# Second top layer of a recommendation tower with samples on partitions, its relu and the third layer in one VectorE instruction

## The chip, the cores and the metric

One Trainium2 chip, one program on 8 cores; each core computes 64 of the 512 samples, and the cores exchange nothing. The metric is the device time of the slowest core in microseconds (us). Before the change it is 157.21 us, the median of three runs (157.07 to 157.3).

## The reference, cut to what matters

```
e = stack([tbl_f[ids[:, f]] for f in range(32)], axis=1)   # 512 x 32 x 64, gathered rows
z = CIN(e, L0_W1, L0_b1, L0_W2, L0_b2)                     # two layers of pairwise products, summed over d: 512 x 192
h = concat([z, dense_ctx], axis=1)                         # 512 x 208
h = max(h @ W_top1 + b_top1, 0)                            # 512 x 512
h = max(h @ W_top2 + b_top2, 0)                            # 512 x 256
y = h @ W_top3                                             # 512 x 1
```

All of it is fp32. The biases of the top layers are b_top1 (drawn around zero, as b_top2 is) and b_top2; the third layer has none. The change touches the last two lines alone.

## The kernel before, in words

A core's 64 samples go in 8 units of 8 samples (U = 8), 512 columns each (8 samples by 64 values of d). GpSimd gathers the table rows by indirect DMA, SyncE's queue (SP) stores them to an HBM scratch and loads them back in the shifted copies that the products need. VectorE (DVE) makes the products of two CIN layers, ScalarE (ACT) rounds parts of them, VectorE and GpSimd form the rests, and TensorE (PE) contracts them with the weights in PSUM. Every engine has one queue, written out by hand in its own block of the program; semaphores connect the blocks. The unit loops run until line 865 on TensorE.

After the last unit the 64 samples come together in the top layers ("the tail"). There, hidden features lie on partitions and the 64 samples in the columns:

- First top layer (lines 867 to 878): four blocks of 128 hidden features. Each block takes two matmuls, one with z1 (line 873; z1 holds the first CIN layer's sums and the context) and one with z2 (line 878; the second CIN layer's sums). The first four are issued ahead of the wait for z2; z2's last sums come from VectorE: relu of the last unit (line 573), sum over d (line 575, helper at 457). The result is in banks 4 to 7.
- Its relu with bias goes block by block, even blocks on VectorE (line 578, helper 470), odd ones on ScalarE (line 739), into t1.
- Second top layer (lines 879 to 885): two blocks of 128 features, four matmuls each, weights wt2, moving operand t1[:, k] (64 columns), into banks 0 and 1. Relu with bias: block 0 on VectorE (line 580), block 1 on ScalarE (line 741).
- Third layer (lines 886 to 889): two matmuls with one column of W_top3 as weights give y as one row of 64; VectorE copies it out of PSUM (line 582), and SP stores it (line 382), from one partition, 64 numbers in a row.

SP loads wt1 and wt2 after the last unit's shifted copies (lines 375 and 376, semaphore s_head), then the copies of x1 for the last unit (line 377), then the context into z1 (line 380). The biases and W_top3 stand in consts_sb, which ScalarE's queue loads at the start (line 666). In the trace an fp32 matmul is two PE instructions and two weight loads (PEld).

Of the kernel before, what the change touches and what calls it, by code (L numbers as in the profile page):

```python
# [5 lines left out]
ALU = mybir.AluOpType  # L6
ACT = mybir.ActivationFunctionType
# [7 lines left out]
P = 128  # L15
CORES = 8
BATCH, F, D = 512, 32, 64
B = BATCH // CORES
N = 512
UB = N // D  # L20
U = B // UB
# [72 lines left out]
SLOTS = 2  # L94
# [3 lines left out]

PICK_SHIFTED = P
PICK = P + P + Q * Q * (B_ARR - 1)  # L100
MASK, MINUS, BIAS, BT, WT3 = 0, 4, 6, 8, 14
CONSTS = 16
CTX = 16
N1, N2 = 512, 256
HEAD_LOADS = 2


def build(nc, ids, table, pick, spread, w1ab, w1x, consts, w2, wt1, wt2, ctxT, out):

    rows = nc.dram_tensor("rows", (U, 2 * F, N), F32, kind="Internal").ap()  # L110

# [13 lines left out]
    with ctx:  # L125
        def sb(name, shape, dt=F32):
            return ctx.enter_context(nc.sbuf_tensor(name, shape, dt))

        def sem(name):
            return ctx.enter_context(nc.semaphore(name))  # L130
# [7 lines left out]
        x_sides = sb("x_sides", [P, 2, N])  # L138
# [4 lines left out]
        feat_x = sb("feat_x", [P, N])  # L143
# [10 lines left out]
        consts_sb = sb("consts_sb", [P, CONSTS])  # L154
# [4 lines left out]
        b1_sb, b2_sb = consts_sb[:, BIAS:BIAS + 1], consts_sb[:, BIAS + 1:BIAS + 2]  # L159
        wt1_sb = sb("wt1_sb", [P, 2, N1])  # L160
        wt2_sb = sb("wt2_sb", [P, N1 // P, N2])
        bt_sb, wt3_sb = consts_sb[:, BT:BT + (N1 + N2) // P], consts_sb[:, WT3:WT3 + N2 // P]
        z1, z2 = sb("z1", [P, B]), sb("z2", [P, B])
        t1 = sb("t1", [P, N1 // P, B])
        t2 = sb("t2", [P, N2 // P, B])
        y_sb = sb("y_sb", [1, B])
        warm = sb("warm", [P, 1])
        zeros = sb("zeros", [P, 2 * P])
        pick_raw = sb("pick_raw", [P, PICK], F16)
# [9 lines left out]
        banks = ctx.enter_context(nc.psum_tensor("banks", [P, 8, N], F32))  # L179
# [2 lines left out]
        first_roll, far_bank = banks[:, 2:2 + T1], banks[:, 7]  # L182
        first_far = far_bank[0:XK]
        last_roll = banks[:, 6:8]
        top1_ps, top2_ps = banks[:, 4:8, 0:B], banks[:, 0:2, 0:B]
        y_ps = banks[0:1, 2 + U % SLOTS, 0:B]

        s_ids, s_idx = sem("s_ids"), sem("s_idx")
        s_gather0 = [sem(f"s_gather0_{n}") for n in range(NG)]
# [17 lines left out]
        s_mult1, s_mult2 = sem("s_mult1"), sem("s_mult2")  # L207
        s_x1, s_z1, s_z1_dve, s_x2, s_z2 = sem("s_x1"), sem("s_z1"), sem("s_z1_dve"), sem("s_x2"), sem("s_z2")
        s_top1, s_t1_act, s_t1_dve = sem("s_top1"), sem("s_t1_act"), sem("s_t1_dve")
        s_top2, s_t2_act, s_t2_dve = sem("s_top2"), sem("s_t2_act"), sem("s_t2_dve")  # L210
        s_y_ps, s_y, s_out = sem("s_y_ps"), sem("s_y"), sem("s_out")


        def made1(unit, n):
# [85 lines left out]
        @block.sync  # L300
        def _(sp):
            def store(u):
                sp.wait_ge(s_gather[u], 16 * NG)
                sp.dma_start(store_dst(u), gathered[:, u].unsqueeze(1).to_broadcast([P, 2, NG * D])).then_inc(s_store[u], 16)

            def load_same(u):
                if u >= SLOTS:
                    last = u - SLOTS
                    if last == 0:
                        sp.wait_ge(s_pair1, made1(last, T1 // GROUP - 1))  # L310
                        sp.wait_ge(s_far, far(0))
                    else:
                        sp.wait_ge(s_same_ps, last)
                sp.dma_start(same[:, u % SLOTS], same_src(u)).then_inc(s_same[u % SLOTS], 16)

            def load_roll(u, g):
                if u >= ROLL_SLOTS:
                    sp.wait_ge(s_pair2, pair2(u - ROLL_SLOTS, PAIRS2 - GROUPS + g))
                for j in range(g * GROUP, (g + 1) * GROUP):
                    sp.dma_start(roll[:, u % ROLL_SLOTS, j], roll_src(u, j)).then_inc(s_roll[u % ROLL_SLOTS][g], 16)  # L320

            def load_sides(u):
                if u >= 2:
                    sp.wait_ge(s_far, far(u - 2))
                c = u % 2
                for side in range(2):
                    sp.dma_start(x_sides[c * XK:(c + 1) * XK, side], side_src(u, side)).then_inc(s_sides[c], 16)

            def load_xa(u):
                sp.wait_ge(s_x1, u + 1)  # L330
                for i in range(A_ARR):
                    if u > SLOTS:
                        sp.wait_ge(s_xa_ps[i], u - SLOTS + 1)
                    src = x1[i:i + (HG - 1) * HSTEP + 1:HSTEP, u % SLOTS].unsqueeze(1).to_broadcast([HG, Q, N])
                    sp.dma_start(xa[:, u % SLOTS, i], src).then_inc(s_xa[u % SLOTS][i], 16)

            def load_layer1(u):
                sp.wait_ge(s_store[u], 16)
                load_same(u)
                load_roll(u, 0)  # L340
                load_roll(u, 1)
                if u % 2 == 0:
                    load_sides(u)
                    sp.wait_ge(s_store[u + 1], 16)
                    load_sides(u + 1)

            def load_layer2(u):
                load_roll(u, 2)
                load_roll(u, 3)

            sp.dma_start(ids_sb[:], ids).then_inc(s_ids, 16)
            sp.dma_start(pick_raw[:], pick).then_inc(s_pick, 16)
            sp.dma_start(w1ab_sb, w1ab).then_inc(s_w1, 16)
            sp.dma_start(w1x_sb, w1x).then_inc(s_w1x, 16)
            store(1)
            sp.wait_ge(s_store[1], 16)
            load_same(1)
            load_roll(1, 0)
            load_roll(1, 1)
            load_sides(1)  # L360
            store(2)
            store(3)
            load_layer1(2)
            load_layer2(1)
            store(4)
            store(5)
            for u in range(3, U):
                load_layer1(u)
                load_layer2(u - 1)
                load_xa(u - 1)  # L370
                if u == 3:
                    store(6)
                    store(7)
            load_layer2(U - 1)
            for dst, src in ((wt1_sb, wt1), (wt2_sb, wt2)):
                sp.dma_start(dst[:], src).then_inc(s_head, 16)
            load_xa(U - 1)
            sp.wait_ge(s_z1, U - SUMS_DVE)
            sp.wait_ge(s_z1_dve, SUMS_DVE)
            sp.dma_start(z1[0:(CTX - 1) * HSTEP + 1:HSTEP], ctxT).then_inc(s_ctx, 16)  # L380
            sp.wait_ge(s_y, 1)
            sp.dma_start(out.rearrange("b o -> o b"), y_sb[:]).then_inc(s_out, 16)
            sp.wait_ge(s_out, 16)

        @block.vector
        def _(dve):
# [82 lines left out]
            def relu(dst, src, bias):  # L469
                return nc.vector.tensor_scalar(dst, src, bias, 0.0, ALU.add, ALU.max)  # L470
# [5 lines left out]
                                               src[:, cols].unsqueeze(1).to_broadcast([P, Q, D]), mask, ALU.mult)  # L476

            nc.vector.memset(zeros[:], 0.0).then_inc(s_zeros, 1)  # L478
            dve.wait_ge(s_zeros, 1)
            nc.vector.tensor_copy(split_x[XK:].rearrange("p (s n) -> p s n", s=2), zeros[XK:].unsqueeze(1).to_broadcast([XK, 2, 2 * P])).then_inc(s_blank, 1)  # L480
            nc.vector.tensor_copy(w1x_split[XK:, 0], zeros[XK:, 0:P]).then_inc(s_blank, 1)
# [94 lines left out]
            for n in range(0, N1 // P, 2):  # L576
                dve.wait_ge(s_top1, n + 1)
                relu(t1[:, n], top1_ps[:, n], bt_sb[:, n:n + 1]).then_inc(s_t1_dve, 1)
            dve.wait_ge(s_top2, 1)
            relu(t2[:, 0], top2_ps[:, 0], bt_sb[:, N1 // P:N1 // P + 1]).then_inc(s_t2_dve, 1)  # L580
            dve.wait_ge(s_y_ps, 1)
            nc.vector.tensor_copy(y_sb[:], y_ps).then_inc(s_y, 1)

        @block.scalar
        def _(act):
# [151 lines left out]
            for n in range(1, N1 // P, 2):  # L737
                act.wait_ge(s_top1, n + 1)
                nc.scalar.activation(t1[:, n], top1_ps[:, n], ACT.Relu, bias=bt_sb[:, n:n + 1]).then_inc(s_t1_act, 1)
            act.wait_ge(s_top2, 2)  # L740
            nc.scalar.activation(t2[:, 1], top2_ps[:, 1], ACT.Relu,
                                 bias=bt_sb[:, N1 // P + 1:N1 // P + 2]).then_inc(s_t2_act, 1)

        @block.tensor
        def _(pe):
# [125 lines left out]
            for n in range(N1 // P):  # L871
                w = slice(n * P, (n + 1) * P)
                nc.tensor.matmul(top1_ps[:, n], wt1_sb[:, 0, w], z1[:], start=True, stop=False)
            pe.wait_ge(s_x2, U)
            pe.wait_ge(s_z2, 1)
            for n in range(N1 // P):
                w = slice(n * P, (n + 1) * P)
                nc.tensor.matmul(top1_ps[:, n], wt1_sb[:, 1, w], z2[:], start=False, stop=True).then_inc(s_top1, 1)
            for n in range(N2 // P):
                for k in range(N1 // P):  # L880
                    if n == 0:
                        pe.wait_ge(s_t1_act if k % 2 else s_t1_dve, k // 2 + 1)
                    last = nc.tensor.matmul(top2_ps[:, n], wt2_sb[:, k, n * P:(n + 1) * P], t1[:, k],  # L883
                                            start=k == 0, stop=k == N1 // P - 1)
                last.then_inc(s_top2, 1)
            for k in range(N2 // P):
                pe.wait_ge(s_t2_act if k % 2 else s_t2_dve, 1)
                last = nc.tensor.matmul(y_ps, wt3_sb[:, k:k + 1], t2[:, k], start=k == 0, stop=k == N2 // P - 1)
            last.then_inc(s_y_ps, 1)


# [66 lines left out]
```

## Time and profile before

| | us |
|---|---|
| median of three timed runs | 157.21 |
| the profiled run, slowest core as timed | 157.76 |
| span of its slowest core (3) | 155.9 |
| spans of all cores | 152.3 to 155.9 |
| TensorE busy in the span | 144.4 (93%) |
| VectorE busy | 125.0 (80%) |
| ScalarE busy | 110.8 (71%) |
| GpSimd busy | 124.5 (80%) |

The span runs from a core's first instruction to its last; the time of a run has some more around it. Busy time is the share in which an engine had an instruction in work; matmuls are pipelined and their ends are modelled. The chain of waits follows the work back from the last instruction, at each step to what released it. In the timeline, a row can merge several instructions of one kind, and square brackets give the idle time of the engine before the row and what ended it.

### The profile page before, as it was taken

To read this page: it belongs to the slowest core of one execution; us is meant where nothing else is said; L and a number is where in the kernel's file an instruction comes from. 1 tells how busy PE (TensorE), PEld (TensorE's weight loads), DVE (VectorE), ACT (ScalarE), POOL (GpSimd) and SP (SyncE) were. 2 spreads that over 40 slices of the span, in tenths; PEclk is the share of its full clock that TensorE was granted. 3 is DMA by queue.
4 is the path that set the end of the run, shared out by engine and by line. 5 is a ranking of instruction groups with operands and counts; after the bars stand their busy time and mean duration, and the time that the engine had idled before them with its cause. 6 is when DMAs were issued, how large, how long until landed. Compare 5 with 4: busy or idle time off the path is not lost.

```text
span 155.9 us, 2110 instructions; the slowest of 8 cores (152.3 to 155.9 us)
## 1 busy us (share of the span) xinstructions
PE 144.4 (93%) x512; PEld 93.5 (60%) x512; DVE 125.0 (80%) x135; ACT 110.8 (71%) x320; POOL 124.5 (80%) x102
## 2 busy tenths in 40 slices
PE   6869869499999999999999999999999999999974
PEld 5653523236646664667468756865687568776773
DVE  2179069999998759876999999889979991999751
ACT  3026174565466899589999987998999789889110
POOL 2765727495899499959899999999999999999100
PEclk9999999999999999999999999999999999999999
DMA  3676894739789379989706992878069403000000
GB/s 33 188 200 179 227 245 125 218 110 222 193 234 366 135 205 288 278 267 241 292 4 211 323 246 94 214 192 339 0 191 312 172 8 127 3 0 4 0 0 0
DMA packets 15822, 26.08 MB, mean 167 GB/s; under 512 B 2242, under 2 KB 4418, under 8 KB 15810
## 3 DMA queue, kind: packets, MB, share of 16 engines
q1 hardware_dynamic: 14722, 24.23, 51.7%
q0 software_dynamic: 512, 0.53, 2.7%
q10 hardware_dynamic: 576, 1.19, 2.5%
q8 instruction: 4, 0.07, 0.2%
q14 instruction: 8, 0.07, 0.2%
HBM read 21.87 MB, written 0.92 MB: 146 GB/s over the span
## 4 chain that ended last, share of the span: by engine, by line
PE 71%; DVE 10%; issue 9%; DMA 4%; ACT 3%; POOL 1%; DVEq 0%; ACTq 0%
PE banks L759 14%; PE banks L784 13%; PE banks L780 13%; PE banks L781 13%; PE banks L774 12%; DVE feat L441 4%; DMA gathered<-in_table,idx 3%; DVE feat L409 3%; DMA ids_sb<-in_ids 1%; PE banks L756 1%; PE banks L883 1%; ACT part L604 1%; PE banks L790 1%; ACT banks L645 1%; DVE w_rest L466 1%
## 5 line engine op out<-in xcount | busy, mean ns | idle before, releaser
L274 POOL TENSOR_TENSOR rest<-feat,part 128x512 fp32r<-128x512 f32 x80 | 107.6, 1381 | 9.8 <-ACT part L604 7.6
L441 DVE TENSOR_TENSOR feat<-banks,roll 128x1024 f32<-128x1024 f32 x64 | 75.2, 1214 | 12.4 <-ACT banks L624 7.2
L604 ACT ACTIVATE part<-feat 128x1024 fp32r<-128x1024 f32 (+1 forms) x62 | 55.5, 914 | 13.2 <-DVE feat L441 6.9
L780 PE MATMUL banks<-part,w_part 128*128 128x512 f32 x100 | 45.8, 458 | 2.7 <-ACT part L604 2.7
L784 PE MATMUL banks<-rest,w_part 128*128 128x512 f32 x100 | 39.8, 430 | 0.2 <-DVE rest L449 0.2
L781 PE MATMUL banks<-part,w_rest 128*128 128x512 f32 x100 | 39.5, 395 | 0.0
L645 ACT ACTIVATE banks<-banks,consts_sb 128x64 f32<-128x64 f32 x104 | 30.2, 302 | 0.0
L759 PE MATMUL banks<-feat,w_sb 128*128 128x512 f32 x64 | 29.2, 596 | 0.5 <-DVE feat L409 0.3
L774 PE MATMUL banks<-feat,w_whole 128*128 128x512 f32 x50 | 25.6, 594 | 1.6 <-DVE feat L441 1.6
L780 PEld LDWEIGHTS banks<-part,w_part 128*128 128x128 f32 x100 | 18.8, 188 | 11.2 <-ACT part L604 4.4
L784 PEld LDWEIGHTS banks<-rest,w_part 128*128 128x128 f32 x100 | 18.7, 188 | 8.6 <-issue 2.4
L645 ACT ACTIVATION_READ_ACCUMULATOR banks<-banks,consts_sb 128x1 f32 x104 | 23.3, 224 | 0.0
L781 PEld LDWEIGHTS banks<-part,w_rest 128*128 128x128 f32 x100 | 18.8, 188 | 7.3 <-issue 3.6
L264 POOL DMA_INDIRECT gathered<-in_table,idx x16 | 15.6, 974 | 8.0 <-issue 5.1
L759 PEld LDWEIGHTS banks<-feat,w_sb 128*128 128x128 f32 x64 | 11.9, 189 | 13.9 <-issue 12.1
L409 DVE TENSOR_TENSOR feat<-banks,roll 128x1024 f32<-128x1024 f32 x14 | 17.0, 1215 | 0.5 <-issue 0.5
L449 DVE TENSOR_TENSOR rest<-feat,part 128x512 fp32r<-128x512 f32 x20 | 16.7, 845 | 0.0
L774 PEld LDWEIGHTS banks<-feat,w_whole 128*128 128x128 f32 x50 | 9.4, 189 | 8.0 <-issue 6.7
L640 ACT ACTIVATE x<-banks,consts_sb 128x512 f32<-128x512 f32 x8 | 5.5, 690 | 7.8 <-PE banks L756 7.8
L624 ACT ACTIVATE banks<-xa 128x512 f32<-128x512 f32 x12 | 7.9, 655 | 0.0
L664 ACT ACTIVATE roll<-banks 128x1024 f32<-128x1024 f32 x4 | 4.1, 1024 | 4.3 <-PE banks L800 2.4
L794 PE MATMUL banks<-zeros 128*128 128x256 f32 x20 | 6.0, 466 | 1.2 <-DVE zeros L478 1.2
(63 smaller groups left out, 77.1 us busy)
## 6 DMA issues: line engine op xcount, KB each, us to landing
roll<-rows SPq DMA_DIRECT2D x56, 256.0 KB, 5.3
xa<-x SPq DMA_DIRECT2D x12, 256.0 KB, 2.5
same<-rows SPq DMA_DIRECT2D x7, 256.0 KB, 3.3
x_sides<-rows SPq DMA_DIRECT2D x14, 128.0 KB, 5.1
wt_sb<-in_wt SPq DMA_DIRECT2D x2, 512.0 KB, 6.5
rows<-gathered SPq DMA_DIRECT2D x7, 128.0 KB, 2.3
feat<-in_w ACTq DMA_DIRECT2D x1, 704.0 KB
feat<-in_w1ab SPq DMA_DIRECT2D x1, 512.0 KB
```

The costliest lines, as they stand in the source:

```text
L264: pool.indirect_dma_start(gathered[:, u, n * D:(n + 1) * D], None, table, bass.IndirectOffsetOnAxis(ap=idx[:, u * NG + n:u * NG + n + 1], ...
L274: nc.gpsimd.tensor_tensor(rest[:, k], feat2[:, q], part[:, k].bitcast(F32), ALU.subtract).then_inc(s_rest_pool, 1)
L409: nc.vector.tensor_tensor(feat1[:, tiles], x.unsqueeze(1).to_broadcast([P, GROUP, N]), shifted, ALU.mult).then_inc(s_pair1, 1)
L441: nc.vector.tensor_tensor(feat2[:, tiles], xa_ps[:, i].unsqueeze(1).to_broadcast([P, GROUP, N]), roll[:, u % ROLL_SLOTS, g * GROUP:(g + 1) ...
L449: nc.vector.tensor_tensor(rest[:, k], feat2[:, q], part[:, k].bitcast(F32), ALU.subtract).then_inc(s_rest_dve, 1)
L604: nc.scalar.activation(part[:, first:last + 1], feat2[:, tiles[0]:tiles[-1] + 1], ACT.Copy).then_inc(s_part, len(tiles))
L645: last = nc.scalar.activation(dst[:, cols], src[:, cols], ACT.Relu, bias=bias, accum_out=z[:, u * UB + b:u * UB + b + 1])
L759: nc.tensor.matmul(ps, w1_sb[:, tile], feat1[:, tile], start=start, stop=stop).then_inc(s_mult1, 1)
L774: nc.tensor.matmul(ps, whole_weights(u, q), feat2[:, q], start=start, stop=stop).then_inc(s_mult2, 1)
L780: nc.tensor.matmul(ps, w2_part[:, w], part[:, k], start=start, stop=False)
L781: nc.tensor.matmul(ps, w2_rest[:, w], part[:, k], start=False, stop=stop).then_inc(s_mult2, 1)
L784: nc.tensor.matmul(ps, w2_part[:, w], rest[:, k], start=start, stop=stop).then_inc(s_mult2, 1)
```

## The change

The second top layer is turned round: t1[:, k] becomes the weights (128 features by 64 samples) and wt2[:, k] the moving operand (256 columns), so samples lie on partitions and the 256 features in the columns of one bank. Its bias can't be a per-partition scalar any more: it comes in by a matmul of a row of 64 ones with the row of b_top2, which is issued behind the first half of the first top layer and opens the accumulation. Relu, the product with W_top3 and the sum over the features are one VectorE instruction, scalar_tensor_tensor with accum_out, which leaves y on 64 partitions. The instructions of the third layer on TensorE, ScalarE's relu and the copy go. W_top3 and b_top2 come as 64 equal rows (top_rows, 64 x 512 numbers, 128 KB) with a third head load into feat_x, which only unit 0 uses; consts_sb gets four columns shorter. The output store has 64 partitions with one number each.

```diff
-HEAD_LOADS = 2
+HEAD_LOADS = 3
...
-        t2 = sb("t2", [P, N2 // P, B])
-        y_sb = sb("y_sb", [1, B])
+        last_rows = feat_x[0:B].rearrange("b (s n) -> b s n", s=2)
+        wt3_sb, bias2_sb = last_rows[:, 0], last_rows[0:1, 1]
+        t2 = x_sides[0:B, 0, 0:N2]
+        ones = sb("ones", [1, B])
+        y_sb = sb("y_sb", [B, 1])
...
-        top1_ps, top2_ps = banks[:, 4:8, 0:B], banks[:, 0:2, 0:B]
-        y_ps = banks[0:1, 2 + U % SLOTS, 0:B]
+        top1_ps, top2_ps = banks[:, 4:8, 0:B], banks[0:B, 0, 0:N2]
...
             load_layer2(U - 1)
-            for dst, src in ((wt1_sb, wt1), (wt2_sb, wt2)):
+            sp.wait_ge(s_split_x, 1)
+            for dst, src in ((wt1_sb, wt1), (wt2_sb, wt2), (last_rows, top_rows)):
                 sp.dma_start(dst[:], src).then_inc(s_head, 16)
...
             sp.wait_ge(s_y, 1)
-            sp.dma_start(out.rearrange("b o -> o b"), y_sb[:]).then_inc(s_out, 16)
+            sp.dma_start(out, y_sb[:]).then_inc(s_out, 16)
...
             nc.vector.memset(zeros[:], 0.0).then_inc(s_zeros, 1)
+            nc.vector.memset(ones[:], 1.0).then_inc(s_ones, 1)
...
+            dve.wait_ge(s_head, 16 * HEAD_LOADS)
             dve.wait_ge(s_top2, 1)
-            relu(t2[:, 0], top2_ps[:, 0], bt_sb[:, N1 // P:N1 // P + 1]).then_inc(s_t2_dve, 1)
-            dve.wait_ge(s_y_ps, 1)
-            nc.vector.tensor_copy(y_sb[:], y_ps).then_inc(s_y, 1)
+            nc.vector.scalar_tensor_tensor(t2, top2_ps, 0.0, wt3_sb, ALU.max, ALU.mult, accum_out=y_sb[:]).then_inc(s_y, 1)
...
-            act.wait_ge(s_top2, 2)
-            nc.scalar.activation(t2[:, 1], top2_ps[:, 1], ACT.Relu,
-                                 bias=bt_sb[:, N1 // P + 1:N1 // P + 2]).then_inc(s_t2_act, 1)
...
+            pe.wait_ge(s_ones, 1)
+            nc.tensor.matmul(top2_ps, ones[:], bias2_sb, start=True, stop=False)
             pe.wait_ge(s_x2, U)
             pe.wait_ge(s_z2, 1)
...
-            for n in range(N2 // P):
-                for k in range(N1 // P):
-                    if n == 0:
-                        pe.wait_ge(s_t1_act if k % 2 else s_t1_dve, k // 2 + 1)
-                    last = nc.tensor.matmul(top2_ps[:, n], wt2_sb[:, k, n * P:(n + 1) * P], t1[:, k],
-                                            start=k == 0, stop=k == N1 // P - 1)
-                last.then_inc(s_top2, 1)
-            for k in range(N2 // P):
-                pe.wait_ge(s_t2_act if k % 2 else s_t2_dve, 1)
-                last = nc.tensor.matmul(y_ps, wt3_sb[:, k:k + 1], t2[:, k], start=k == 0, stop=k == N2 // P - 1)
-            last.then_inc(s_y_ps, 1)
+            for k in range(N1 // P):
+                pe.wait_ge(s_t1_act if k % 2 else s_t1_dve, k // 2 + 1)
+                total = nc.tensor.matmul(top2_ps, t1[:, k], wt2_sb[:, k], start=False, stop=k == N1 // P - 1)
+            total.then_inc(s_top2, 1)
```

## Rows read from the trace of the kernel before

**Rows 1.** The page's head and its first part: busy us (share) x instructions.

```profile
span 155.9 us, 2110 instructions; the slowest of 8 cores (152.3 to 155.9 us)
...
PE 144.4 (93%) x512; PEld 93.5 (60%) x512; DVE 125.0 (80%) x135; ACT 110.8 (71%) x320; POOL 124.5 (80%) x102
```

**Rows 2.** Timeline of the tail, core 3: start us, us, engine, line, instruction [idle before].

```profile
148.74 1.00 PE L873 MATMUL banks<-z,wt_sb 128*128 128x64 f32 x8
148.94 0.75 DVE L470 TENSOR_SCALAR x<-banks,consts_sb 128x512 f32<-128x512 f32 x1 [1.62 <-PE banks L784]
149.73 0.69 DVE L457 TENSOR_REDUCE z<-x 128x8 f32<-128x512 f32 x1
...
150.56 1.08 PE L878 MATMUL banks<-z,wt_sb 128*128 128x64 f32 x8 [0.82 <-DVE z L457]
151.00 0.28 DVE L470 TENSOR_SCALAR t<-banks,consts_sb 128x64 f32<-128x64 f32 x1 [0.59 <-PE banks L878]
151.29 0.70 ACT L739 ACTIVATE t<-banks,consts_sb 128x64 f32<-128x64 f32 x2 [5.71 <-PE banks L878]
...
151.45 0.28 DVE L470 TENSOR_SCALAR t<-banks,consts_sb 128x64 f32<-128x64 f32 x1 [0.16 <-PE banks L878]
151.47 1.96 PE L883 MATMUL banks<-t,wt_sb 128*128 128x64 f32 x16
...
154.14 0.21 DVE L582 COPY y_sb<-banks 1x64 f32<-1x64 f32 x1 [1.28 <-PE banks L888]
154.38 0.33 SPq L382 DMA_DIRECT2D out_y<-y_sb  x1
```

**Rows 3.** Chain that ended last, second top layer, core 3: start us, us, what.

```profile
151.63 1.81 PE banks L883 x16
```

**Rows 4.** Timeline of TensorE in the warm-up.

```profile
5.70 1.46 PE L794 MATMUL banks<-zeros 128*128 128x256 f32 x6
```

**Rows 5.** Line view of the warm-up: ns of one, min/median/max; first and last start.

```profile
L794 PE MATMUL banks<-zeros x20: 379/379/796, 1.2 to 6.8; 128*128 128x256 f32 x20
```

**Rows 6.** Tile view of consts_sb by form: scalar_tensor_tensor, ns of one.

```profile
L388 DVE SCALAR_TENSOR_TENSOR split_x<-part_x,consts_sb,banks x4: 739/748/753, 34.9 to 101.8; 128x512 fp32r<-128x512 f32 x3, 64x512 fp32r<-64x512 f32 x1
...
L388 DVE SCALAR_TENSOR_TENSOR w1x_split<-w1x_part,consts_sb,w1x_sum x2: 343/794/1246, 14.5 to 25.9; 64x128 fp32r<-64x128 f32 x2
```

**Rows 7.** Timeline of one ScalarE relu with a sum.

```profile
138.95 0.27 ACT L645 ACTIVATE banks<-banks,consts_sb 128x64 f32<-128x64 f32 x1
139.14 0.19 ACT L645 ACTIVATION_READ_ACCUMULATOR banks<-banks,consts_sb 128x1 f32 x1
```

**Rows 8.** SP's waits at the end: us in total, times, longest.

```profile
SPq L125 <- DMA out_y<-y_sb: 0.8, 1, 0.8
```

**Rows 9.** Tile view of consts_sb: ns of its DMA issue.

```profile
L666 ACTq DMA_DIRECT2D consts_sb<-in_consts x1: 399/399/399, 0.7 to 0.7; - x1
```

**Rows 10.** Tile view of z: ns of the context's DMA issue.

```profile
L380 SPq DMA_DIRECT2D z<-in_ctxT x1: 583/583/583, 133.9 to 133.9; - x1
```

**Rows 11.** DMA view: KB, us from issue to landing.

```profile
z<-in_ctxT SPq DMA_DIRECT2D x1, 4.0 KB, 1.9
```

**Rows 12.** Timeline of SP's queue around the head loads.

```profile
115.97 1.05 SPq L376 DMA_DIRECT2D wt_sb<-in_wt  x2
127.38 1.18 SPq L335 DMA_DIRECT2D xa<-x  x2
```

**Rows 13.** Timeline of VectorE at the start.

```profile
4.46 0.35 DVE L484 CAST rest<-pick_raw 128x368 fp32r<-128x368 f16 x1 [2.48 <-DMA pick_raw<-in_pick]
```

**Rows 14.** Core 5 by stretch: us, PE, PEld, DVE, ACT, POOL busy, granted clock, DMA.

```profile
146.00:147.00 1.00, 0.18 (x2) 0.16 (x2) 0.69 (x2) 0.00 (x0) 0.00 (x0) 1.00 0.00 0
...
149.00:150.00 1.00, 1.00 (x7) 1.00 (x6) 0.28 (x1) 0.00 (x0) 0.00 (x0) 0.50 0.00 0
```

**Rows 15.** Chain that ended last on core 5, second top layer.

```profile
147.94 2.89 PE banks L883 x16
```

**Rows 16.** Core 3 by stretch, the same columns.

```profile
152.00:153.00 1.00, 1.00 (x11) 1.00 (x11) 0.28 (x1) 0.00 (x0) 0.00 (x0) 1.00 0.00 0
```

More of the change, by code:

```diff
@@ L100, with build @@
 PICK = P + P + Q * Q * (B_ARR - 1)
-MASK, MINUS, BIAS, BT, WT3 = 0, 4, 6, 8, 14
-CONSTS = 16
+MASK, MINUS, BIAS, BT = 0, 4, 6, 8
+CONSTS = 12
 CTX = 16
 N1, N2 = 512, 256
-HEAD_LOADS = 2
-def build(nc, ids, table, pick, spread, w1ab, w1x, consts, w2, wt1, wt2, ctxT, out):
+HEAD_LOADS = 3
+def build(nc, ids, table, pick, spread, w1ab, w1x, consts, w2, wt1, wt2, top_rows, ctxT, out):
     rows = nc.dram_tensor("rows", (U, 2 * F, N), F32, kind="Internal").ap()
@@ L161, in build @@
         wt2_sb = sb("wt2_sb", [P, N1 // P, N2])
-        bt_sb, wt3_sb = consts_sb[:, BT:BT + (N1 + N2) // P], consts_sb[:, WT3:WT3 + N2 // P]
+        bt_sb = consts_sb[:, BT:BT + N1 // P]
         z1, z2 = sb("z1", [P, B]), sb("z2", [P, B])
         t1 = sb("t1", [P, N1 // P, B])
-        t2 = sb("t2", [P, N2 // P, B])
-        y_sb = sb("y_sb", [1, B])
+        last_rows = feat_x[0:B].rearrange("b (s n) -> b s n", s=2)
[3 more added lines that the diff above has]
+        y_sb = sb("y_sb", [B, 1])
         warm = sb("warm", [P, 1])
@@ L209, in build @@
         s_top1, s_t1_act, s_t1_dve = sem("s_top1"), sem("s_t1_act"), sem("s_t1_dve")
-        s_top2, s_t2_act, s_t2_dve = sem("s_top2"), sem("s_t2_act"), sem("s_t2_dve")
-        s_y_ps, s_y, s_out = sem("s_y_ps"), sem("s_y"), sem("s_out")
+        s_ones, s_top2, s_y, s_out = sem("s_ones"), sem("s_top2"), sem("s_y"), sem("s_out")
         def made1(unit, n):
@@ L936 @@
             np.stack([x["L0_rec_b1"][order], x["L0_rec_b2"]], axis=1),
-            x["b_top1"].reshape(N1 // P, P).T, x["b_top2"].reshape(N2 // P, P).T,
-            x["W_top3"].reshape(N2 // P, P).T], axis=1),
+            x["b_top1"].reshape(N1 // P, P).T], axis=1),
+        "top_rows": np.broadcast_to(np.stack([x["W_top3"].reshape(N2), x["b_top2"]]), (B, 2, N2)),
         "w2": w2[:, list(W2_ORDER)],
```

## The prediction

> **What bounds the kernel now.** I began with the page: the time of a run is that of its slowest core, here core 3, and there TensorE is busy for 93% of the span; the cores lie between 152.3 and 155.9 us [rows 1]. So a saving elsewhere is worth something only where TensorE waits or has ended. Then the chain of waits from its end: after the last unit it is one line of work with no second branch, so each nanosecond there is a nanosecond of the result. Last the timeline of that stretch, for the order inside it [rows 2]: relu of x2 (148.94), sum over d (149.73), the second half of the first top layer (150.56), its four relus, alternately on VectorE and ScalarE, sixteen passes of the second top layer (151.47), then relu, third layer, copy, output DMA (issued 154.38). In the chain, the second layer has 1.81 us [rows 3]; from its end at 153.43 to the end of the copy at 154.35 come ScalarE's relu, the third layer and the copy [rows 2].
>
> The profiled run took 157.76 us, 1.86 more than the span of 155.9. The three runs that were timed have a median of 157.21, 0.55 less. I sum differences against the profiled run and carry them over to the median.
>
> **TensorE, second layer.** Removed: 8 matmuls with 64 columns, in fp32 two passes each, so 16 passes. They go from 151.47 and end at 153.43 [rows 2]; so a pass follows the last by about 0.113 us (1.81/16, [rows 3]). Added in their place: 4 matmuls with t1 as weights and 256 columns of wt2, so 8 passes. A 256-column fp32 pass stands in the trace, in the warm-up: six take 1.46 us, and one is 0.379 long [rows 4, 5], so they follow each other by (1.46 - 0.379)/5 = 0.216. The new layer lasts 7 x 0.216 + 0.379 = 1.89 and ends at 153.36, 0.07 before the old one. Four times the columns per pass, half the passes: nothing much is won, since the narrow passes already ran at a floor of twice their share of columns.
>
> t1 is now the stationary operand, so its relus stand ahead of weight loads and not of matmuls. They are ready at 151.28 and 151.73 (VectorE, 0.28 each), 151.60 and 151.99 (ScalarE, 0.70 for two) [rows 2]; the four matmuls want them at 151.47, 151.90, 152.33 and 152.77, in the order 151.28, 151.60, 151.73, 151.99. None is late, by 0.19 at the closest. Bounds for this part: -0.07 if so; if the first weight load came 0.1 after its relu and could not be pulled ahead, +0.1.
>
> **TensorE, the bias.** One matmul is added, 1 row by 64 by 256 columns, two passes, 0.216 + 0.379 = 0.60 from start to end. It stands behind the first half of the top layer, which ends at 149.74, and the second half can't go before the sum over d, which ends at 150.42 and lets it start at 150.56 [rows 2]. The last pass of the first half starts some 0.275 before its end, so the bias runs from about 149.58 to 150.18. Cost nothing, with 0.2 to 0.4 of cover; if the cover were gone it would cost two passes, 0.43.
>
> **VectorE and what goes.** The copy, ScalarE's relu and the third layer's matmuls go: from the end of the second layer to the end of the copy it was 154.35 - 153.43 = 0.92. In their place stands one scalar_tensor_tensor of 64 x 256, PSUM and SBUF in, with accumulation. The same instruction without accumulation takes 0.748 for 512 columns and 0.343 for 128 at its quickest [rows 6], so 1.055 ns a column and 0.343 + 128 x 0.001055 = 0.48 for 256. The accumulation has no row on VectorE. Lower end: nothing. Upper end: the rate halves, 0.75, and a read of the accumulator follows, 0.19. The nearest row is ScalarE's relu with a sum, where an accumulator read follows and ends 139.33 against 139.22 for the main instruction [rows 7]: +0.11. I take that: 0.02 + 0.48 + 0.11 = 0.61, so y is there at 153.97 rather than 154.35. TensorE's 0.07 and 0.31 here are 0.38 together. In the Trainium skill, VectorE: DVE Perf Modes, section "Two Vector instructions with no wait between them", an operation that also writes out its accumulator counts as two instructions. By that rule the 0.11 stays; without it the sum would be 0.11 lower; no row of before shows it for VectorE.
>
> **The output transfer.** y lay on one partition, 64 numbers in a row; now it lies on 64 partitions, one number each, so one piece of 256 bytes becomes 64 of 4. Before: 0.33 to issue [rows 2], and SP then waits 0.8 for the landing [rows 8], so 1.13 from issue to landing. Issue: 0.399 for the constants (128 small rows), 0.583 for the context (16 rows) [rows 9, 10], so +0.07 to +0.26. Landing: the context, 16 pieces, takes 1.9 from issue [rows 11]; but it reads HBM, and the output only writes there. So from +0.07 in all (landing as before, shortest issue) to +0.77 (as the context). Of the two, the nearest in direction is the output itself; I take +0.20: the middle of the issue bounds, 0.16, and a guess of 0.04 for 63 more pieces.
>
> **Edits at nothing.** The third head load (128 KB, one more issue of some 0.58, and a wait for the far split of unit 0, long given) stands behind the two weight loads that end at 117.02; the next entry in SP's queue waits until 127.38 for the relu of x1 [rows 12]: 10 us of cover, and no other SP load follows the x1 copies until the context. ScalarE's queue ends earlier and nothing stands behind. VectorE waits for the third head load in front of its last instruction alone; the two weight loads are followed by 30 us of layer 2. The memset of ones (64 numbers) falls in front of 2.48 us of idle time on VectorE [rows 13]. The consts rows are 16 bytes shorter: nothing.
>
> **Sum.** -0.07 - 0.31 + 0.20 = -0.18: the profiled run 157.76 to 157.58, the median 157.21 to 157.03, 0.11% less. A measurement of this kernel tells no less than about 0.2%, 0.31 us, from no change, so the forecast lies in "same", though on its faster side.
>
> **Rivals.**
> (a) Faster: the small pieces cost only their issue, +0.07, and the accumulator read nothing, so -0.07 - 0.42 + 0.07 = -0.42, 156.79. For it: a landing of 0.8 after the issue is short, and 256 bytes stay 256 bytes. Against: the context, 16 pieces of little size, needed 1.9 [rows 11].
> (b) Slower, the other side: the transfer of 64 four-byte pieces lands as late as the context, +0.77 against -0.38 won: +0.39, 157.60. It decides from +0.69 on, a landing 1.82 us after the issue. For it: 1.9 of the context. Against: the HBM read inside that. In the Trainium skill, DMA: Bandwidth & Descriptors, section "Specifications", transfers under 512 bytes make the DMA engine read, change and write. Both outputs are below that size; no run here shows what 4 bytes cost.
> (c) VectorE's accumulation halves the rate: 0.75 + 0.19 rather than 0.59, +0.35, so -0.18 + 0.35 = +0.17, 157.38; within "same". Against: one of the two inputs lies in PSUM, as in [rows 6].
> (d) TensorE's clock falls in the stretch. On core 5 TensorE was busy for 0.18 of the microsecond from 146 to 147, waiting for VectorE, and from 149 to 150 the granted clock was 0.50, the 1.2 GHz level; the second layer took 2.89 us in the chain there. On core 3 it stayed at 1.00, the 2.4 GHz level [rows 14 to 16]. The same fall on the slowest core would cost 2.89 - 1.81 = 1.08, as eight wide passes of which five run at half speed do (5 x 0.216 more): 157.03 + 1.08 = 158.1. Against: the bias matmul puts work into just that wait, and the slow core kept its clock before.
>
> **How the numbers follow.** Forecast 0.42; (a) 0.33; (b) 0.14; (c) 0.07; (d) 0.04. (a) is faster by over 0.2% (below 156.90) nearly throughout, and the forecast's own range, 156.8 to 157.4, has some of it: faster 0.36. Slower (above 157.52): (b), (d) and little of (c): 0.19. Same: 0.45. The range takes in (a) with 0.1 to spare below, where the accumulation is hidden too, and (b) with 0.1 to spare above, leaving (d) out: 156.6 to 157.7.
>
> **What would show it.** In the changed trace: the second layer in eight passes 0.216 apart, over 1.89 after its start (right) or with gaps in front of its weight loads (wrong); two bias passes ended before the sum over d; one VectorE instruction of 0.48 on 64 x 256, with or without an accumulator read behind; the output's issue between 0.40 and 0.58, and SP's wait for it, 0.8 before: below 1.0 is the forecast, 1.2 and more is (b). I am wrong if y is not ready 0.3 to 0.5 earlier, counted from the end of the second half of the first top layer, or if the transfer takes back all of that.

## The result, and the profile after

The changed kernel takes 162.56 us, the kernel before beside it 157.37 us (medians of 6 runs each): a ratio of 1.0322, 95% interval 1.0281 to 1.0363. The forecast was 157.03, range 156.6 to 157.7. It is slower by 5.2 us, on every core: the spans are 158.8 to 160.6 us, where they were 152.3 to 155.9 [rows 1]. (Some runs had the cores of a die at a lower clock and took longer; they are left out of the ratios, and where a kernel below had its profile in such a run, only its last transfer is read.)

The page's head and its first part (busy us, share, instructions):

```profile
span 160.6 us, 2092 instructions; the slowest of 8 cores (158.8 to 160.6 us)
...
PE 146.0 (91%) x502; PEld 93.2 (58%) x502; DVE 124.5 (78%) x136; ACT 110.6 (69%) x319; POOL 123.9 (77%) x102
```

Each engine's busy time is within 1.6 us of what it was; the span is longer by 4.7 us. The timeline of the tail on core 0 (start us, us):

```profile
148.08 0.75 DVE L472 TENSOR_SCALAR x<-banks,consts_sb 128x512 f32<-128x512 f32 x1 [1.61 <-PE banks L783]
...
148.81 0.64 PE L874 MATMUL banks<-feat_x,ones 1*64 1x256 f32 x2
148.87 0.69 DVE L459 TENSOR_REDUCE z<-x 128x8 f32<-128x512 f32 x1
...
149.70 1.08 PE L879 MATMUL banks<-z,wt_sb 128*128 128x64 f32 x8 [0.25 <-DVE z L459]
150.14 0.28 DVE L472 TENSOR_SCALAR t<-banks,consts_sb 128x64 f32<-128x64 f32 x1 [0.59 <-PE banks L879]
150.43 0.70 ACT L741 ACTIVATE t<-banks,consts_sb 128x64 f32<-128x64 f32 x2 [5.69 <-PE banks L879]
...
150.70 1.49 PEld L882 LDWEIGHTS banks<-wt_sb,t 128*64 128x64 f32 x8
150.71 1.94 PE L882 MATMUL banks<-wt_sb,t 128*64 128x256 f32 x8
152.76 0.42 DVE L584 SCALAR_TENSOR_TENSOR x_sides<-banks,feat_x 64x256 f32<-64x256 f32 x1 [1.89 <-PE banks L882]
153.11 0.08 DVE L584 DVE_READ_ACCUMULATOR x_sides<-banks,feat_x 64x1 f32 x1
153.22 0.54 SPq L384 DMA_DIRECT2D out_y<-y_sb  x1
```

And the end of the chain of waits on that core:

```profile
149.70 1.08 PE banks L879 x8
150.78 1.89 PE banks L882 x8
...
152.76 0.42 DVE x_sides L584
```

Counted from the start of the second half of the first top layer, y is there after 153.19 - 149.70 = 3.49 us; before it was 154.35 - 150.56 = 3.79 [rows 2]. So the arithmetic of the change is 0.30 faster, where 0.38 was forecast. Then comes the store. Before it issued in 0.33 and SP waited 0.8 [rows 2, 8]; now the issue takes 0.54 and SP waits (total us, times, longest), here 6.4 and on the eight cores 6.1 to 6.6:

```profile
SPq L384 <- DVE x_sides L584: 19.6, 1, 19.6
SPq L125 <- DMA out_y<-y_sb: 6.4, 1, 6.4
SPq L125 <- PEq L125: 0.2, 1, 0.2
```

The DMA view of the same core says it with the time from issue to landing, beside the context, which takes what it took before [rows 11]:

```profile
feat_x<-in_top_rows SPq DMA_DIRECT2D x1, 128.0 KB, 8.6
...
z<-in_ctxT SPq DMA_DIRECT2D x1, 4.0 KB, 1.9
out_y<-y_sb SPq DMA_DIRECT2D x1, 0.2 KB, 7.0
```

The sum: -0.30 + 0.21 + 5.6 = +5.5 in the tail. On this core the second half of the first top layer also started at 149.70, where core 3 had 150.56 in the profiled run before, -0.86; together +4.6, against +4.7 for the span. The store's packets themselves took little of it. The DMA view of 153 to 161 us, in 40 slices of 0.2, holds all 80 packets (64 pieces and 16 more) in one or two slices, near 154.5:

```profile
DMA  0000000100000000000000000000000000000000
GB/s 0 0 0 0 0 0 0 2 0 0 0 0 0 0 0 0 0 0 0 0 0 0 0 0 0 0 0 0 0 0 0 0 0 0 0 0 0 0 0 0
DMA packets 80, 0.00 MB, mean 0 GB/s; under 512 B 80, under 2 KB 80, under 8 KB 80
```

The packets were done some 1.4 us after the issue began; SP learned of the landing at 160.2. So some 5.6 us lie between the last packet and the news that all had landed.

### The profile page after: what moved, and what is told of

Read it like the earlier page. It is cut to its first block, busy times and chain, and to the rows that moved or that the text cites. A ratio compares the mean times of both kernels' runs of the same rounds, so it can differ in the third digit from the quotient of the medians.

```text
span 160.6 us, 2092 instructions; the slowest of 8 cores (158.8 to 160.6 us)
## 1 busy us (share of the span) xinstructions
PE 146.0 (91%) x502; PEld 93.2 (58%) x502; DVE 124.5 (78%) x136; ACT 110.6 (69%) x319; POOL 123.9 (77%) x102
## 4 chain that ended last, share of the span: by engine, by line
PE 55%; DMA 15%; SPq 8%; DVE 5%; ACT 5%; issue 4%; POOL 2%; DVEq 0%; ACTq 0%
PE banks L779 11%; PE banks L783 11%; PE banks L780 11%; PE banks L758 11%; DMA roll<-rows 9%; PE banks L773 9%; SPq L321 5%; DMA rows<-gathered 3%; ACT part L606 2%; DMA gathered<-in_table,idx 2%; POOL gathered L265 2%; ACT banks L647 2%; DVE feat L443 2%; DVE feat L411 1%; SPq L305 1%
## 5 line engine op out<-in xcount | busy, mean ns | idle before, releaser
L793 PE MATMUL banks<-zeros 128*128 128x256 f32 x20 | 6.8, 515 | 1.2 <-DVE zeros L480 1.2
L615 ACT ACTIVATE banks<-x_sides 128x512 f32<-128x512 f32 (+1 forms) x4 | 2.4, 598 | 6.4 <-DMA x_sides<-rows 6.4
```

## The experiments

My theory after the profile: the 64 four-byte pieces, all written into the same 256 bytes of HBM, cost the 5 us, and nothing else in the change does. A piece here is one stretch of bytes that lie side by side at both ends of a transfer. Rivals: the read of one number from each of 64 partitions; the size of a piece, wherever it goes; engines that get in each other's way; the rest of the change.

**Without the pieces.** y_cols is a tile of 64 x 32 whose first column takes the accumulation (in the kernel that column is still called y_sb; it is written out here).

```diff
-            nc.vector.scalar_tensor_tensor(..., accum_out=y_sb[:]).then_inc(s_y, 1)
+            nc.vector.scalar_tensor_tensor(..., accum_out=y_cols[:, 0:1]).then_inc(s_y, 1)
+            dve.wait_ge(s_y, 1)
+            nc.vector.transpose(y_rows[:], y_cols[:]).then_inc(s_y, 1)
...
-            sp.dma_start(out, y_sb[:]).then_inc(s_out, 16)
+            sp.dma_start(out.rearrange("(r c) o -> r (c o)", c=32), y_rows[0:33:32]).then_inc(s_out, 16)
```

> The changed kernel, but y is turned on VectorE (a 32x32 block transpose of a 64x32 tile) into two rows of 32 numbers, and the store has two pieces of 128 bytes. My theory: the 64 four-byte pieces alone cost the 5 us (SP waits 6.4 us for the landing, 0.8 before), so the wait falls to 0.8 to 1.2, the transpose costs 0.1 to 0.3, and the time comes to 156.8 to 157.4, against 162.6 with the pieces. Rival: the time is lost elsewhere too (the third head load, the turned layer), and this kernel stays at 158.5 or more.

The profiled run took 156.16 us. The tail on its slowest core (timeline; below, SP's wait):

```profile
151.69 0.42 DVE L587 SCALAR_TENSOR_TENSOR x_sides<-banks,feat_x 64x256 f32<-64x256 f32 x1 [1.92 <-PE banks L887]
152.04 0.08 DVE L587 DVE_READ_ACCUMULATOR x_sides<-banks,feat_x 64x1 f32 x1
152.15 0.20 DVE L589 STREAM_TRANSPOSE y_rows<-y_cols 64x32 f32<-64x32 f32 x1
152.38 0.63 SPq L385 DMA_DIRECT2D out_y<-y_rows  x1
```
```profile
SPq L125 <- DMA out_y<-y_rows: 0.9, 1, 0.9
```

The wait is 0.9, close to the 0.8 of before, and the 5 us are gone with everything else of the change still there: third head load, bias, turned layer, accumulation. The time of this one run lies under the range that was expected. A second series gives the same kernel's time beside the kernel before:

> The same kernel as e1_two_rows (y turned on VectorE into two rows of 32, stored as two pieces of 128 bytes), for its time beside the kernel before. From its first profile: VectorE's instruction and read 0.43, transpose 0.20, issue 0.63, wait 0.9. Against the kernel before (0.92 from the second layer to y, issue 0.33, wait 0.8): second layer -0.07, 0.05 + 0.43 + 0.03 + 0.20 = 0.71 for 0.92, issue and wait +0.4: sum +0.1. So within 0.4 of the kernel before on either side, if nothing else in the change costs or saves; under 156.8 if the main part runs earlier as well.

Ratio to the kernel before 0.998, interval 0.9944 to 1.0017: no difference that can be told, within some 0.9 us on the faster side and 0.3 on the slower. The rest of the change costs nothing that shows; by the rows above, what it wins goes to the transpose (0.20) and the longer issue (0.63 for 0.33).

**The pieces alone, in the kernel before.** Its one row of y is spread to every second number, so its store falls into 64 pieces from one partition.

```diff
-        y_sb = sb("y_sb", [1, B])
+        y_sb = x_sides[0:1, 0, 0:2 * B].rearrange("o (b t) -> o b t", t=2)[:, :, 0]
... (the copy and the store use this view)
```

> The kernel before, but y is copied to every second number of its one row, so that the store is cut into 64 pieces of four bytes from one partition. If the pieces are the cause (whichever way they are read), SP's wait for the landing goes from 0.8 to about 6.4 us and the time to about 162.8 to 163.3. Rival: reading one number from each of 64 partitions is the cause; then this kernel stays at 157.2 to 157.7 with a wait under 1.5.

SP's wait on core 7:

```profile
SPq L382 <- DVE x_sides L582: 19.9, 1, 19.9
SPq L125 <- DMA out_y<-x_sides: 6.4, 1, 6.4
```

6.4 us here, 5.7 to 7.7 on the eight cores; the time that was expected has no comparison here. So it is the pieces, and not the 64 partitions that they come from.

**The pieces apart.** Here and in the next ones out, or the part of it that is not stored at the end, gets zeros from a row of SBUF ahead of the last x1 copies; the final store is

```diff
-            sp.dma_start(out, y_sb[:]).then_inc(s_out, 16)
+            sp.dma_start(apart[:, 0:1], y_sb[:]).then_inc(s_out, 16)     # apart: HBM, (64, 128)
```

> The changed kernel, but each of the 64 numbers is stored 512 bytes from the next in an HBM scratch; out gets zeros earlier, so y is left out of it. Theory 1, writes to one place wait for each other (all 64 pieces lie within 256 bytes of HBM): the wait falls to 0.8 to 1.8 us, the time to 156.8 to 158.0. Theory 2, a four-byte write to HBM is slow wherever it goes: the wait stays at 5.5 to 6.5 and the time at 162 to 163.

```profile
SPq L126 <- DMA apart<-y_sb: 1.2, 1, 1.2
```

1.2 us, on every core. The same 64 pieces from the same 64 partitions, 512 bytes apart in HBM, cost 0.4 more than one row did. A four-byte write as such isn't slow; many side by side are.

**Fewer pieces, side by side.** The first 16, then the first 32 numbers:

```diff
-            sp.dma_start(out, y_sb[:]).then_inc(s_out, 16)
+            sp.dma_start(out[0:16], y_sb[0:16]).then_inc(s_out, 16)
```

> The changed kernel, but only the first 16 numbers are stored at the end, as 16 pieces of four bytes into 64 bytes of HBM; the other 48 get zeros earlier, so three quarters of y are left out. If the cost goes with the number of pieces that wait for each other, (6.4 - 0.8) x 16/64 = 1.4 remains: a wait of about 2.2 us and a time of 158 to 158.6. If any store of short pieces has a fixed price, the wait stays near 6.4 and the time near 162.5. If what counts is how many engines write at once, 16 pieces keep all of that, and the wait lies between.

> The changed kernel, but only the first 32 numbers are stored at the end, two pieces per engine; the other half of y gets zeros earlier and is left out. Theory 1 (each further piece of an engine beside its last costs 1.8): a wait of 2.8. Theory 2 (all pieces in the 256 bytes count, 64 cost 5.4 more than 16, so 0.11 each): also 2.8 if linear; if only a full 256 bytes is slow, 1.0 to 1.3.

SP's wait with 16, on core 4, and with 32, on core 3 (2.8 to 3.1 on the others):

```profile
SPq L385 <- DVE x_sides L585: 19.7, 1, 19.7
SPq L125 <- DMA out_y<-y_sb: 1.0, 1, 1.0
```
```profile
SPq L125 <- DMA out_y<-y_sb: 3.1, 1, 3.1
```

1.0, about 3 and 6.4: from 16 to 32 pieces (3.0 - 1.0)/16 = 0.12 each, from 32 to 64 (6.4 - 3.0)/32 = 0.11 each. The first was below the 2.2 that I had for it: 16 pieces side by side cost no more than 64 pieces apart (1.2), so the price starts at about that count. With 32, theories 1 and 2 both had 2.8, so this run does not tell them apart; that only a full 256 bytes is slow, it does rule out. Its time was 158.9 us.

**One engine or sixteen.** With 16 pieces each engine may have had one, with 64 four; so the step could have been an engine's own second piece. Two kernels ask that. In the first the samples stand in another order on the partitions, so that pieces that follow each other in the transfer lie 64 bytes apart; in the second 61 numbers go, which can't be shared out evenly.

```diff
-            sp.dma_start(out, y_sb[:]).then_inc(s_out, 16)
+            sp.dma_start(out.rearrange("(j e) o -> e j o", e=16), y_sb[:]).then_inc(s_out, 16)
...
-        samples = slice(c * B, (c + 1) * B)
+        samples = c * B + np.arange(B).reshape(4, 16).T.reshape(B)
```

> The changed kernel with the samples in another order on the partitions, so that the four pieces an engine takes, one after another, lie 64 bytes apart in HBM, and not side by side; still 64 pieces of four bytes into the same 256 bytes, still 16 engines. Theory 1, an engine's next piece waits for its last where both fall into one small block of HBM (the wait rose from 1.0 with one piece per engine to 6.4 with four, 1.8 for each further piece), and 64 bytes are far enough: a wait of 1.0 to 1.4, time 156.5 to 157.3. Theory 2, the block is larger than 64 bytes, or what counts is 64 pieces in 256 bytes by whichever engine: the wait stays at 5.5 to 7.

```diff
-            sp.dma_start(out, y_sb[:]).then_inc(s_out, 16)
+            sp.dma_start(out[0:61], y_sb[0:61]).then_inc(s_out, 16)
```

> The changed kernel, but the store at the end has 61 numbers (61 can't be shared out evenly, so I expect one engine to take all); the last three get zeros earlier, so they are left out of y. Theory 1, each piece of an engine waits for its last one to the same place, 1.8 us each: 1.0 + 60 x 1.8 = 109, time some 265. Theory 2, engines that write into each other's place hold each other up: a single engine has no such partner, the wait falls to 1 to 2.5.

SP's wait in the first (core 3) and in the second (core 1):

```profile
SPq L125 <- DMA out_y<-y_sb: 6.9, 1, 6.9
```
```profile
SPq L125 <- DMA out_y<-y_sb: 8.6, 1, 8.6
```

The other order changes nothing: 6.9 (6.2 to 7.0 on the eight cores), and a ratio to the kernel before of 1.0365 (1.0314 to 1.0417). In the second both of my theories missed: not 109 us and not 1 to 2.5, but 8.6 (8.2 to 8.7 on the eight cores, time 164.3), more than the 6.4 of the changed kernel with three pieces fewer. Its DMA view holds 62 packets, 61 pieces and one more, where the changed kernel has 16 more; that fits a single engine, though no view names the engines. So the cost is not 1.8 us for each further piece of an engine, and engines in each other's way are not needed for it. What stays is the count of pieces side by side, in whichever order; but the price of one is not fixed. From 16 pieces on, it is 0.11 to 0.13 us in the kernels with 16 more packets, and (8.6 - 1.0)/45 = 0.17 here; why it is higher here is not shown.

**How large the place is, and whether it is HBM's.** Pieces of four bytes at a pitch of 64 bytes; pieces of 64 bytes side by side; and four-byte pieces side by side into a row of SBUF, from which one row goes to out.

```diff
-            sp.dma_start(out, y_sb[:]).then_inc(s_out, 16)
+            sp.dma_start(apart[:, 0:1], y_sb[:]).then_inc(s_out, 16)     # apart: HBM, (64, 16)
```

> The changed kernel, but each of the 64 numbers is stored 64 bytes from the next in an HBM scratch (four to every 256 bytes, 4 KB in all); out gets zeros earlier, so y is left out of it. So far the wait goes by the count of four-byte pieces that fall into the same 256 bytes, whichever engines bring them: 1.0 for 16, about 3 for 32, 6.4 for 64, and 1.2 for 64 pieces 512 bytes apart. Theory 1, the place in which pieces wait for each other is some 256 to 512 bytes: four to a place, a wait of 1.0 to 1.4. Theory 2, the place is as large as 4 KB: the wait stays at 6 to 7.

```diff
+            sp.dma_start(apart, t2[:, 0:16]).then_inc(s_out, 16)         # in place of the store of y
```

> The changed kernel, but the store at the end has 64 pieces of 64 bytes, side by side in an HBM scratch of 4 KB (16 columns of t2 for each sample); out gets zeros earlier, so y is left out of it. Theory 1, only several pieces in the same 256 bytes or so wait for each other, about 0.11 us a piece: four to a place, a wait of 1.0 to 1.4. Theory 2, every piece under some size pays by itself, wherever it goes: 6 or more.

```diff
+            sp.dma_start(y_row[:], y_sb[:]).then_inc(s_out, 16)          # y_row: SBUF, (1, 64)
+            sp.wait_ge(s_out, 16)
+            sp.dma_start(out.rearrange("b o -> o b"), y_row[:]).then_inc(s_out, 16)
```

> The changed kernel, but the 64 numbers first go by DMA into one row of SBUF, 64 pieces of four bytes side by side, and from there as one piece of 256 bytes to out. Theory 1, waiting for each other is a thing of HBM: the first transfer lands 1.0 to 1.5 us after its issue ends, then 0.33 issue and 0.8 wait; the time is 162.6 - 5.6 + 1.2 + 0.5 = 158.2 to 159.2. Theory 2, four-byte writes to one place are slow anywhere: the first transfer takes 6 to 7 as well, and the time is 163.5 to 164.5.

SP's waits in the three, in this order:

```profile
SPq L126 <- DMA apart<-y_sb: 1.2, 1, 1.2
```
```profile
SPq L126 <- DMA apart<-x_sides: 1.2, 1, 1.2
```
```profile
SPq L386 <- DMA y_row<-y_sb: 1.2, 1, 1.2
SPq L125 <- DMA out_y<-y_row: 0.8, 1, 0.8
```

1.2 us each (times of 157.0, 158.07 and 159.11 us). Into SBUF, 64 four-byte pieces side by side land like any others, so the price belongs to writes into HBM. On the size of the place in which pieces hold each other up: were the place 64 bytes, the four lines of the changed kernel would each hold 16 pieces and cost what 16 pieces in 64 bytes did, 1.0; were it 128, two times 32, about 3. It was 6.4, so it is 256 bytes or more. Were it 2 KB, a pitch of 64 would put 32 into each and cost 3; it cost 1.2. So it lies between 256 bytes and 1 KB, if the count in one place decides and different places work side by side. That last condition was not tested. If places have to wait for each other too, one of 64 bytes fits the same runs: then every four-byte piece that shares its 64 bytes with others pays, 64 of them in the changed kernel, 32 and 16 in the kernels with fewer, and none at a pitch of 64 or where a piece fills its 64 bytes. A store with 16 pieces in each of four places far apart would tell the two apart. What the memory does in 0.11 us for a piece is not shown.

**Two queues.** The two rows of 32, each stored by its own queue:

```diff
-            sp.dma_start(out.rearrange("(r c) o -> r (c o)", c=32), y_rows[0:33:32]).then_inc(s_out, 16)
+            sp.dma_start(out_rows[0:1], y_rows[0:1]).then_inc(s_out, 16)
...
+            act.wait_ge(s_y, 2)
+            act.dma_start(out_rows[1:2], y_rows[32:33]).then_inc(s_out_act, 16)
+            act.wait_ge(s_out_act, 16)
```

> The kernel with y turned into two rows, but each row is stored by its own queue, one by SyncE's and one by ScalarE's, both with one piece of 128 bytes. With two pieces in one transfer the issue took 0.63 and the wait 0.9 to 1.0. If one piece each issues in 0.33 as the output before did, and both land 0.8 to 0.9 later, this saves 0.3 to 0.4 of that kernel's tail: 0.3 to 0.4 under it and 0.2 to 0.6 under the kernel before (ratio 0.996 to 0.999). Rival: ScalarE's issue is the slower or the two rows' writes wait for each other; then nothing is saved, ratio 0.998 to 1.002.

Timeline of SP and of ScalarE's queue at the end, and SP's wait:

```profile
153.48 0.33 SPq L386 DMA_DIRECT2D out_y<-y_rows  x1
```
```profile
153.49 0.48 ACTq L750 DMA_DIRECT2D out_y<-y_rows  x1
```
```profile
SPq L125 <- DMA out_y<-y_rows: 0.8, 1, 0.8
```

157.07 us (median of 12 runs) against 157.52 for the kernel before (15 runs), ratio 0.9962, interval 0.9931 to 0.9992: 0.1 to 0.7% less than the kernel before, a small gain. That a second queue beats one transfer of both rows is not shown: the interval of that kernel, 0.9944 to 1.0017, overlaps this one, and the two were not timed side by side. By its tail on core 5 this kernel should be about even with the kernel before (3.75 us from the second half of the first top layer to the turned rows, before 3.79 to y; on SP issue and wait are the same, and ScalarE's issue is 0.15 longer). So the gain is not in the transfer.

TensorE's clock is where the two kernels differ. In the profiled run before, the granted clock fell from 1.00 to 0.50, from the 2.4 GHz to the 1.2 GHz level, on four of the eight cores before the second top layer had ended. The layer takes 1.81 us in the chain of waits on the other four; on cores 0, 4 and 7 it took (core 5 stands in [rows 15])

```profile
149.04 1.89 PE banks L883 x16
148.57 2.06 PE banks L883 x16
148.95 2.04 PE banks L883 x16
```

On each core TensorE had been idle for 0.82 us ahead of the second half of the first top layer [rows 2]. With the bias matmul 0.25 of that is left, and in the profiled runs of the changed kernel, of the two rows and of the two queues the layer takes 1.88 to 1.89 us on all eight cores, with the clock at 1.00 until it ends. SP's wait for y, which begins behind the context's issue, was 19.9 to 20.0 us on the four cores that kept their clock and 20.1 to 21.1 on those that did not. Core 5 before, and core 5 with two queues, where it is 19.9 on every core with the transpose in it:

```profile
SPq L382 <- DVE y_sb L582: 21.1, 1, 21.1
```
```profile
SPq L386 <- DVE y_rows L590: 19.9, 1, 19.9
```

The timed runs fit this: the slowest core's mean granted clock was 0.975 to 0.991 in 13 of the 15 runs before and 0.997 or more in the other two; with two queues it was 0.989 in 2 of 12 and 0.998 or more in the rest. So the bias matmul, which gives TensorE work in that wait, is the likely source of the gain. It is argued and not shown: no run adds the bias matmul alone.

## Why the prediction was wrong, point by point

- **What bounds the kernel**: right; the tail is one line, and each delay in it came out in the result. The landing of the last store is part of it, and so its 5.6 us came out in full.
- **Second layer on TensorE**: forecast eight passes in 1.89 and 0.07 gained; measured 1.94 (0.05 more), and its start came 1.01 after that of the first top layer's second half where it was 0.91 before: its first weight load, now of t1, stands at 150.70, though t1's first block was ready at 150.42. What that load waited for the runs do not show. Together +0.08 instead of -0.07 (from the start of that second half to the second layer's end 2.95, before 2.87), inside the step's bounds of -0.07 to +0.1.
- **The bias**: right. 148.81 to 149.45, ended before the sum over d (149.56); no cost, with 0.11 of cover where 0.2 to 0.4 was forecast.
- **VectorE**: forecast 0.59, measured 0.43: 0.42 for the instruction (0.48 forecast), and the accumulator's read, 0.08, starts within it and ends 0.01 behind it (0.11 forecast). Instead of 0.92 from the second layer's end (152.65) to y there are 0.54: -0.38, forecast -0.31. The Trainium skill, VectorE: DVE Perf Modes, section "Two Vector instructions with no wait between them", has an operation with accumulator output as two instructions; the trace agrees, with a read of 0.08.
- **y ready 0.38 earlier**: measured 0.30. Right in kind; the size is 0.08 short, as VectorE won 0.07 more and TensorE lost 0.15 more than forecast.
- **The output transfer**: the step that failed. I had +0.20, between +0.07 and +0.77; it was +0.21 for the issue, inside its bounds, and +5.6 for the wait, over seven times my upper end in all, and it took back the whole gain, which was one of my signs of being wrong. The upper end came from the context's load, 16 pieces [rows 11], which writes each piece into another SBUF partition. I had no row of many pieces written into one place of HBM, took the nearest row for a bound, and priced the landing of 63 more pieces at a guess of 0.04 in all, where it cost 5.6: some 0.11 for each piece past the first 16 or so.
- **Rivals**: (b) named the place, the sign and the point from which it decides (+0.69), but with 157.60 it had a thirteenth of the loss (0.39 of 5.2), and a chance of 0.14. (a) and (c) did not happen. (d) did not either: the second layer kept the 2.4 GHz level on all eight cores, and on core 0 the granted clock fell only from 155 on, after TensorE's work had ended. What I missed is the other side of (d): the fall was there in the kernel before, on four of eight cores, and I took as my base the slowest core of the profiled run, which had kept its clock. Where the slowest core has the fall, the change should win more than my sum holds. What stood behind (b), the Trainium skill, DMA: Bandwidth & Descriptors, section "Specifications", by which transfers under 512 bytes are read, changed and written: these runs agree in part. A piece under 512 bytes costs little by itself (64 pieces of four bytes, 512 or 64 bytes apart, 1.2 us, one row 0.8); the price came where dozens of four-byte pieces lie side by side. Whether they are read, changed and written there no run shows.
- **Edits at nothing**: right. The third load is issued at 116.29 and SP's next entry at 126.50; with the pieces removed the rest of the change shows no difference (ratio 0.998, interval 0.9944 to 1.0017).

## What to carry to other kernels

The last store belongs to the critical line with its landing, not with its bytes: count the small pieces that lie side by side in HBM before a result is left one number to a partition. If it is, a small block transpose on VectorE (0.20 us here) or a detour over SBUF (1.7 us, from one issue at 154.03 to the next at 155.75) is cheaper than 64 pieces side by side (5.6 us). Look at the clock of all cores, too, and not of the profiled run's slowest alone: a wait of TensorE that costs nothing on one core was followed by a fall of the clock on four others. And where the trace has no row of the same kind in the same direction, the nearest row is no bound: such a step keeps its chance of being far out.

## What the runs showed of the hardware that I had not expected

- Four-byte DMA writes side by side in HBM: SP's wait was 1.0 us for 16, about 3 for 32, 6.4 for 64, and 8.6 for 61, a count that can't be shared out evenly. The same 64 pieces 64 or 512 bytes apart, or side by side in SBUF: 1.2.
- The packets of the store of 64 all ran within some 0.2 us, 5.6 us ahead of the end of the wait: the DMA's busy share does not show such a cost, only the wait for the landing does.
- VectorE's accumulator read takes 0.08 us and all but 0.01 of it overlaps the instruction ahead of it.
- A transfer of two pieces, from partitions 0 and 32, took 0.63 us to issue, one piece 0.33, 64 pieces 0.50 to 0.61, 61 pieces 0.25.
- TensorE's granted clock fell to the 1.2 GHz level in the second top layer on four of eight cores, all of which had the same 0.82 us of idle time just before; with 0.25 it fell on none of the eight cores of four profiled runs.
